# Half a rounding moved to VectorE, the second FFN piece's high products kept together, and the last output piece stored through two queues

## The chip, the cores and the metric

The kernel runs on one core of one Trainium2 chip. The metric is the device time of one execution in microseconds, taken as the median of several runs. The engines that matter here are TensorE (matrix products and transposes), VectorE and ScalarE (elementwise work), GpSimd (a few casts and fills) and SyncE, which issues nearly all DMA transfers from its own queue. The engines run their own instruction streams and meet only at semaphores.

## The reference

The input `x` has two batches of 64 tokens, 128 rows in all, with 1024 features. The context `ctx` has two batches of 1024 x 1024. Three residual blocks follow each other, each behind a layer norm:

- Cross product: the normed x and the context are both rounded to 8-bit steps (scale, zero point, clip to 0..255), and `x = x + q1 @ q2` per batch.
- Attention: 32 query heads share 8 key and value heads of width 32, with rotary embedding and a causal mask over 64 tokens; `x = x + attention @ Wo.T`.
- FFN: an int8 weight with a scale per output column, a bias, and a rank-16 correction: `x = x + n @ (qweight * scales).T + bias + 2 * (n @ lora_A.T) @ lora_B.T`.

All in float32; the output is 128 x 1024.

## The kernel before

Tokens lie on the 128 partitions. The contraction of 1024 is cut into eight k tiles of 128 (`KT`).

**The context.** SP issues nine loads for it at the start (L294 and L297): seven k tiles of 1 MB, each with both batches, and the last k tile in two halves of 512 columns (`LAST_PIECES`). Behind them in SP's queue stand the weights. Each tile is rounded to bytes as it lands: VectorE's `quantise` (L556 to L561) takes both batches of tiles 0 to 5 and batch 0 of tiles 6 and 7; ScalarE's `quantise_second` (L359 to L363) takes batch 1 of tile 6 in one instruction of 1024 columns (L366) and batch 1 of tile 7 in two halves. VectorE counts its roundings in `s_u8`, ScalarE in `s_u8a`. TensorE's `cross(k, j)` (L753 to L763) does six products for k tile k and column half j: three stationary operands (the two parts of a shift, and the rounded x) for each of two batches, which lie on two halves of the array's columns. In tiles 0 to 5 both halves follow each other. Then come two products that only keep TensorE going, and the last two tiles in the order tile 6 half 0, tile 7 half 0, tile 6 half 1, tile 7 half 1 (L771 to L777), with waits on both counters ahead of the first and of each half of tile 7. VectorE forms x1 from each half as it is done (L586), and the mean, the transposes and the projections follow. SP waits for the last roundings, too (L311 and L312), before it issues the loads of Wo, as these overwrite the context.

**The FFN.** The normed input is split into a high and a low part (`n_hi`, `n_lo`), and the output columns are cut into three pieces of 256, 512 and 256 columns (`OUT_PIECES`). `product(n, src, j, k0, k1)` (L956 to L966) does the products of part n, piece j and k tiles k0 to k1 - 1. Piece 0 carries lora_A's 32 columns beside its own. When piece 0 is done, ScalarE spreads lora_A's result (L439), TensorE transposes it (L982), ScalarE copies it (L444) and VectorE subtracts the copy to get its low part (L695). That is the stationary operand `lora` of two lora_B products (L988). The order on TensorE from the transpose's place on is written by hand:

```
            product(0, n_hi, 1, 0, 2)
            pe.wait_ge(s_dn, 1)
            nc.tensor.transpose(LDP[:, 0:P], dn4, ident).then_inc(s_ldT, 1)
            product(0, n_hi, 1, 2, 6)
            ...
            product(0, n_hi, 1, 6, KT)
            product(1, n_lo, 1, 0, KT)
```

Between the two last high calls stand the wait for `lora` and the two lora_B products. VectorE scales each finished piece out of the accumulator (`scaled`, L703), adds lora_B's two halves to the residual (`add_lora`, L718), and adds the two (`final`, L711), in the order scaled 0, add_lora 0 and 1, final 0, scaled 1, final 1, scaled 2, final 2.

**The stores.** SP waits for each piece's `s_fin` and issues its store of 128 rows (L318 to L320), then waits until all three have landed (L321). ScalarE's last instruction before the program's end is the copy at L444; its own DMA queue was used for two small loads at the very start (L326 and L327).

Of the kernel before, what the change touches and what calls it, by code (L numbers as in the profile page):

```python
# [13 lines left out]
P = 128  # L14
B, T, E = 2, 64, 1024
KT = E // P
# [32 lines left out]
LAST_PIECES = [slice(0, HALF), slice(HALF, E)]  # L49
OUT_PIECES = [(0, HALF // 2), (HALF // 2, HALF), (HALF + HALF // 2, HALF // 2)]  # L50
# [5 lines left out]
def unit(b, k):  # L56

    return k * B + b
# [9 lines left out]
def build(nc, x, ctx_in, ctx_last, params, consts, wk_in, wv_in, wq_in, wo_in, qwT, aT, bT, bias, scales, out):  # L68
    with ExitStack() as es:
# [3 lines left out]
        def sem(name):  # L73
            return es.enter_context(nc.semaphore(name))

        def at(name, address, shape, dt):

            return nc.alloc_sbuf_tensor_at(name, shape, dt, offset=address)
# [62 lines left out]
        n_hi, n_lo = (at(name, raw_at + 4 * (late_at + (2 + j) * E), [P, KT, P], F32R)  # L141
                      for j, name in enumerate(("n_hi", "n_lo")))
# [14 lines left out]
        outs = att[:, 0:E]  # L157
# [30 lines left out]
        s_out = sem("out_stored")  # L188
# [19 lines left out]
        s_u8 = sem("ctx_rounded")  # L208
        s_u8a = sem("last_ctx_rounded_by_scalar")
# [45 lines left out]
        s_xl, s_ff, s_t, s_fin = sem("x2_plus_lora"), sem("ffn_done"), sem("scaled_ready"), sem("final_ready")  # L255
# [8 lines left out]
        def ctx_words(b, k, cols):  # L264

            width = cols.stop - cols.start
            at0 = unit(b, k) * E + cols.start if k < KT - 1 else unit(0, k) * E + B * cols.start + b * width
            return raw[:, at0:at0 + width]
# [19 lines left out]
        @block.sync  # L288
        def _(sp):
            sp.dma_start(xs[:, :], x).then_inc(s_x, 16)  # L290
            raw_v = raw[:, :].rearrange("p (k b n) -> p k b n", k=KT, b=B)
            last_words = raw[:, B * (KT - 1) * E:]
            for k in range(KT - 1):
                sp.dma_start(raw_v[:, k], ctx_in[k]).then_inc(s_ctx[k], 16)  # L294
            for j, cols in enumerate(LAST_PIECES):
                c0, c1 = B * cols.start, B * cols.stop
                sp.dma_start(last_words[:, c0:c1], ctx_last[:, c0:c1]).then_inc(s_ctx[KT - 1 + j], 16)  # L297
            sp.dma_start(cst[:, P:C_ALL], consts[:, P:C_ALL]).then_inc(s_tabs, 16)
            sp.dma_start(wk[:, :, :], wk_in).then_inc(s_wk, 16)

            for c in range(4):
                h, kk = divmod(c, 2)
                ks = slice(4 * kk, 4 * kk + 4)
                sp.dma_start(wq[:, h, ks, :], wq_in[c]).then_inc(s_wq[c], 16)
                if c == 0:
                    sp.dma_start(aTs[:, :, :], aT.rearrange("p (k n) -> p k n", k=KT)).then_inc(s_aT, 16)
                    sp.dma_start(bTs[:, :], bT).then_inc(s_bT, 16)
                if c == 1:
                    sp.dma_start(wv[:, :, :], wv_in).then_inc(s_wv, 16)

            sp.wait_ge(s_u8, B * (KT - 2) + 1 + len(LAST_PIECES))  # L311
            sp.wait_ge(s_u8a, 1 + len(LAST_PIECES))  # L312
            for c in range(4):
                sp.dma_start(wo[:, 2 * c:2 * c + 2, :], wo_in[c]).then_inc(s_wo[c], 16)
            sp.dma_start(qw_words, qwT.rearrange("(k p) n -> p k n", p=P)).then_inc(s_qw, 16)
            sp.dma_start(bia, bias.partition_broadcast(P)).then_inc(s_bia, 16)
            sp.dma_start(scl, scales.partition_broadcast(P)).then_inc(s_scl, 16)
            for j, (at0, n) in enumerate(OUT_PIECES):  # L318
                sp.wait_ge(s_fin, j + 1)
                sp.dma_start(out[:, at0:at0 + n], outs[:, at0:at0 + n]).then_inc(s_out, 16)  # L320
            sp.wait_ge(s_out, 16 * len(OUT_PIECES))  # L321


        @block.scalar
        def _(act):
# [33 lines left out]
            def quantise_second(k, cols):  # L359

                u = unit(1, k)
                nc.scalar.activation(ctx_bytes[:, u * E:(u + 1) * E, 0][:, cols], ctx_words(1, k, cols),  # L362
                                     ACT.Identity, scale=sc[:, 1:2], bias=par[:, Z2:Z2 + 1]).then_inc(s_u8a, 1)  # L363

            act.wait_ge(s_ctx[KT - 2], 16)
            quantise_second(KT - 2, slice(0, E))  # L366
            for j, cols in enumerate(LAST_PIECES):
                act.wait_ge(s_ctx[KT - 1 + j], 16)
                quantise_second(KT - 1, cols)
# [72 lines left out]
            deviation(2)  # L442
            act.wait_ge(s_ldT, 1)
            nc.scalar.activation(lora[:, :], LDP[:, 0:P], ACT.Copy, scale=LORA_SCALE).then_inc(s_lh, 1)  # L444


        @block.gpsimd
# [25 lines left out]
        def _(dve):  # L473
# [82 lines left out]
            def quantise(b, k, cols):  # L556

                u = unit(b, k)
                to = ctx_bytes[:, u * E:(u + 1) * E, 0]
                nc.vector.tensor_scalar(to[:, cols], ctx_words(b, k, cols), sc[:, 1:2], par[:, Z2:Z2 + 1],  # L560
                                        ALU.mult, ALU.add).then_inc(s_u8, 1)  # L561
# [6 lines left out]
            for k in range(KT - 1):  # L568
                dve.wait_ge(s_ctx[k], 16)
                if k == 1:  # L570

                    dve.wait_ge(s_q1, 1)
                    nc.vector.tensor_scalar(rowsum[:, 1:2], rowsum[:, 0:1], sc[:, 6:7], sc[:, 7:8],  # L573
                                            ALU.mult, ALU.add).then_inc(s_row, 1)
                if k % 2 == 0:
                    dve.wait_ge(s_fill[k // 2], 1)
                for b in range(B if k < KT - 2 else 1):
                    quantise(b, k, slice(0, E))
            for j, cols in enumerate(LAST_PIECES):
                dve.wait_ge(s_ctx[KT - 1 + j], 16)  # L580
                quantise(0, KT - 1, cols)
# [150 lines left out]
        def _(pe):  # L732
            def keep_warm(n, spare):

                for _ in range(n):
                    nc.tensor.matmul(spare[:, 0:HALF], warmb[:, 0:P], warmb[:, :], start=True, stop=True)  # L736
# [16 lines left out]
            def cross(k, j):  # L753

                c0, c1 = LAST_PIECES[j].start, LAST_PIECES[j].stop
                for n, lhsT in enumerate((lambda toks: shift_parts[:, 0, :], lambda toks: shift_parts[:, 1, :],
                                          lambda toks: q1T[:, k, toks])):
                    for b in range(B):
                        toks = slice(b * T, (b + 1) * T)
                        at0 = unit(b, k) * E  # L760
                        last = nc.tensor.matmul(XP[j][toks, 0:c1 - c0], lhsT(toks), ctxq[:, at0 + c0:at0 + c1],  # L761
                                                start=(k == 0 and n == 0), stop=(k == KT - 1 and n == 2))
                if k == KT - 1:  # L763
                    last.then_inc(s_xp, 1)
# [3 lines left out]
                for j in range(len(LAST_PIECES)):  # L768
                    cross(k, j)
            keep_warm(WARM_0, bank[6])  # L770
            pe.wait_ge(s_u8, B * (KT - 2) + 1)  # L771
            pe.wait_ge(s_u8a, 1)
            for j in range(len(LAST_PIECES)):
                cross(KT - 2, j)
                pe.wait_ge(s_u8, B * (KT - 2) + 2 + j)
                pe.wait_ge(s_u8a, 2 + j)
                cross(KT - 1, j)  # L777
            pe.wait_ge(s_cst, 16)
# [178 lines left out]
            def product(n, src, j, k0, k1):  # L957

                at0, cols = OUT_PIECES[j]
                first = at0 if j == 0 else at0 + A_COLS  # L960
                width = cols + A_COLS if j == 0 else cols
                for k in range(k0, k1):
                    last = nc.tensor.matmul(FFP[j][:, 0:width], src[:, k, :], qwa[:, k, first:first + width],  # L963
                                            start=(n == 0 and k == 0), stop=(n == 1 and k == KT - 1))
                if n == 1 and k1 == KT:
                    last.then_inc(s_ff, 1)  # L966
# [13 lines left out]
            product(0, n_hi, 1, 0, 2)  # L980
            pe.wait_ge(s_dn, 1)
            nc.tensor.transpose(LDP[:, 0:P], dn4, ident).then_inc(s_ldT, 1)  # L982
            product(0, n_hi, 1, 2, 6)

            pe.wait_ge(s_bF, 2)
            pe.wait_ge(s_lora, 1)
            for h, cols in halves():
                nc.tensor.matmul(LUP[h][:, :], lora[:, :], bF[:, cols], start=True, stop=True).then_inc(s_lu, 1)  # L988
            product(0, n_hi, 1, 6, KT)
            product(1, n_lo, 1, 0, KT)  # L990
            product(0, n_hi, 2, 0, KT)
            product(1, n_lo, 2, 0, KT)
# [66 lines left out]
```

## Time and profile before

| | us |
|---|---|
| median of 3 runs | 88.11 (88.07 to 88.12) |
| the profiled execution | 87.89 |
| its span, first to last instruction | 86.1 |
| TensorE busy | 72.9 (85%) |
| VectorE busy | 54.1 (63%) |
| ScalarE busy | 32.1 (37%) |
| GpSimd busy | 23.1 (27%) |

The span is cut into busy times of engines and into a chain: from the last instruction back, at each step to what released it. The busy times overlap each other; the chain does not. The DMA engines are busy at 9 tenths or more from the second to the twenty-sixth of forty slices of the span, with the context and the weights, then nearly idle until the output. TensorE's granted clock is at its full level in all slices.

### The profile page before, as it was taken

The numbers are of one execution on the slowest core, as the hardware profiler recorded it, in microseconds if no ns is written. First come the engines' busy times: TensorE is split into PE (matmuls) and PEld (weight loads), VectorE is DVE, ScalarE is ACT, GpSimd is POOL, SyncE is SP. The second block draws the span as 40 slices with busy tenths as digits, with TensorE's granted clock in tenths as the row PEclk, the third lists the DMA queues.
The fourth block names the chain that finished last, engine by engine and source line by source line (L and its number), as shares of the span: only waits on it lengthen the run. The fifth ranks groups of instructions, "written<-read, shape, count | busy, mean of one in ns | idle before, by whom it ended". The sixth has DMA issues, their size and how long they took to land.

```text
span 86.1 us, 1357 instructions
## 1 busy us (share of the span) xinstructions
PE 72.9 (85%) x534; PEld 43.7 (51%) x535; DVE 54.1 (63%) x113; ACT 32.1 (37%) x56; POOL 23.1 (27%) x17
## 2 busy tenths in 40 slices
PE   0019659977799999999999999999899999999950
PEld 0003135332253885446866555466478648786840
DVE  4488999997467456005306994898953428658670
ACT  2400360000671980001069649752649703460000
POOL 7990039900000006990000000079910000000000
PEclk9999999999999999999999999999999999999999
DMA  3899999999999999999999999920000000000122
GB/s 30 313 395 423 434 426 423 426 423 411 411 423 426 375 436 426 407 423 407 415 421 409 417 383 358 401 101 11 0 0 0 8 0 0 0 0 0 61 81 102
DMA packets 5878, 22.83 MB, mean 265 GB/s; under 512 B 624, under 2 KB 2288, under 8 KB 4208
## 3 DMA queue, kind: packets, MB, share of 16 engines
q1 hardware_dynamic: 5584, 22.68, 66.0%
q10 hardware_dynamic: 288, 0.07, 0.4%
q8 instruction: 4, 0.07, 0.3%
q14 instruction: 2, 0.02, 0.1%
HBM read 22.22 MB, written 0.52 MB: 264 GB/s over the span
## 4 chain that ended last, share of the span: by engine, by line
PE 63%; DMA 21%; DVE 6%; SPq 4%; ACT 2%; issue 1%; ACTq 0%
PE bank L795 25%; DMA raw<-ctx_dram 21%; PE bank L869 13%; PE bank L963 9%; PE bank L761 3%; SPq L294 3%; PE bank L822 2%; PE bank L833 2%; DVE ctxq L632 2%; DVE rmax L630 2%; ACT ctxq L362 1%; PE bank L846 1%; PE bank L789 1%; PE bank L811 1%; PE bank L854 1%
## 5 line engine op out<-in xcount | busy, mean ns | idle before, releaser
L869 PE MATMUL bank<-raw,turned 128*128 128x512 f32 (+2 forms) x48 | 15.3, 455 | 0.0
L795 PE MATMUL bank<-wq,nT 128*128 128x512 f32 x32 | 14.9, 599 | 0.0
L560 DVE TENSOR_SCALAR ctxq<-raw,sc,par 128x1024 uint8<-128x1024 f32 (+1 forms) x15 | 12.3, 870 | 2.7 <-DMA raw<-ctx_dram 1.4
L761 PE MATMUL bank<-ctxq,shift_parts 128*64 128x512 f16 x64 | 9.8, 384 | 2.0 <-DVE ctxq L560 1.2
L736 PE MATMUL bank<-warmb 128*128 128x512 bf16 x17 | 6.2, 510 | 6.2 <-DVE stats L526 6.0
L869 PEld LDWEIGHTS bank<-raw,turned 128*128 128x128 f32 x48 | 8.6, 190 | 4.6 <-issue 4.0
L795 PEld LDWEIGHTS bank<-wq,nT 128*128 128x128 f32 x32 | 5.7, 190 | 5.1 <-issue 4.7
L453 POOL TENSOR_SCALAR x0r<-xs,rowsum 128x1024 f32<-128x1024 f32 x1 | 5.1, 5132 | 5.6 <-DVE rowsum L573 5.6
L761 PEld LDWEIGHTS bank<-ctxq,shift_parts 128*64 128x64 f16 x64 | 3.1, 109 | 7.0 <-DVE ctxq L560 4.2
L362 ACT ACTIVATE ctxq<-raw,par,sc 128x512 uint8<-128x512 f32 (+1 forms) x3 | 2.9, 960 | 9.8 <-DMA raw<-ctx_dram 9.3
L736 PEld LDWEIGHTS bank<-warmb 128*128 128x128 bf16 x18 | 1.8, 118 | 9.1 <-issue 8.8
L761 PE MATMUL bank<-ctxq,q1T 128*64 128x512 f16 x32 | 6.2, 379 | 0.0
L469 POOL CAST qwa<-raw 128x2048 fp32r<-128x2048 int8 x3 | 5.6, 1897 | 0.0
L630 DVE TENSOR_REDUCE rmax<-bank 128x8 f32<-128x512 f32 x4 | 2.7, 686 | 4.5 <-PE bank L822 4.5
L605 DVE TENSOR_TENSOR ctxq<-bank,rot_tab 128x512 f32<-128x512 f32 x2 | 1.4, 692 | 6.5 <-PE bank L795 6.5
L285 POOL MEMSET ctxq<- 128x2048 f32 x3 | 5.3, 1807 | 0.0
L455 POOL CAST bF<-bTs 128x1024 fp32r<-128x1024 f32 x1 | 1.0, 1039 | 15.7 <-DMA bTs<-bT_dram 15.7
L963 PE MATMUL bank<-qwa,n_hi 128*128 128x288 f32 (+2 forms) x24 | 5.2, 333 | 0.0
L463 POOL CAST qwa<-aTs 128x128 fp32r<-128x128 f32 x1 | 0.3, 296 | 17.5 <-issue 17.5
L459 POOL TENSOR_TENSOR bF<-bTs,bF 32x1024 fp32r<-32x1024 f32 x2 | 4.7, 2372 | 0.2
L963 PE MATMUL bank<-qwa,n_lo 128*128 128x288 f32 (+2 forms) x24 | 4.6, 326 | 0.0
L963 PEld LDWEIGHTS bank<-qwa,n_hi 128*128 128x128 f32 x24 | 3.7, 191 | 0.5 <-issue 0.3
(116 smaller groups left out, 116.2 us busy)
## 6 DMA issues: line engine op xcount, KB each, us to landing
raw<-ctx_dram SPq DMA_DIRECT2D x7, 1024.0 KB, 12.1
wq<-wq_dram SPq DMA_DIRECT2D x4, 1024.0 KB, 22.3
raw<-wo_dram SPq DMA_DIRECT2D x4, 1024.0 KB, 22.2
raw<-ctx_last_dram SPq DMA_DIRECT2D x2, 512.0 KB, 19.1
wk<-wk_dram SPq DMA_DIRECT2D x1, 1024.0 KB, 21.2
wv<-wv_dram SPq DMA_DIRECT2D x1, 1024.0 KB, 21.1
raw<-qwT_dram SPq DMA_DIRECT2D x1, 1024.0 KB, 21.5
xs<-x_dram SPq DMA_DIRECT2D x1, 512.0 KB, 3.9
```

The source lines that it names most:

```text
L285: engine.memset(words, HALF_FILL).then_inc(s_fill[c], 1)
L362: nc.scalar.activation(ctx_bytes[:, u * E:(u + 1) * E, 0][:, cols], ctx_words(1, k, cols), ACT.Identity, scale=sc[:, 1:2], bias=par[:, Z2: ...
L453: nc.gpsimd.tensor_scalar(x0r[:, :], xs[:, :], rowsum[:, 1:2], 0.0, ALU.add, ALU.add).then_inc(s_x0r, 1)
L459: nc.gpsimd.tensor_tensor(bF[rows, :], bTs[rows, :], bF[rows, :], ALU.subtract).then_inc(s_bF, 1)
L469: nc.gpsimd.tensor_copy(*wide(piece)).then_inc(s_qwf, 1)
L560: nc.vector.tensor_scalar(to[:, cols], ctx_words(b, k, cols), sc[:, 1:2], par[:, Z2:Z2 + 1], ALU.mult, ALU.add).then_inc(s_u8, 1)
L630: nc.vector.tensor_reduce(top, s4, AX.X, ALU.max).then_inc(s_max, 1)
L736: nc.tensor.matmul(spare[:, 0:HALF], warmb[:, 0:P], warmb[:, :], start=True, stop=True)
L761: last = nc.tensor.matmul(XP[j][toks, 0:c1 - c0], lhsT(toks), ctxq[:, at0 + c0:at0 + c1], start=(k == 0 and n == 0), stop=(k == KT - 1 and ...
L795: last = nc.tensor.matmul(dst, nT[:, k, :], weight(k), start=(k == 0), stop=(k == KT - 1))
L869: last = nc.tensor.matmul(WOP[j][:, 0:n], cT[:, k, :], wo_row[:, k, row0:row0 + n], start=(k == 0), stop=(k == KT - 1))
L963: last = nc.tensor.matmul(FFP[j][:, 0:width], src[:, k, :], qwa[:, k, first:first + width], start=(n == 0 and k == 0), stop=(n == 1 and k ...
```

## The change

Three edits. Batch 1 of k tile 6 is rounded by two engines: ScalarE takes columns 0 to 511, VectorE columns 512 to 1023 behind its batch 0; the counts in the waits follow, and TensorE does both halves of tile 6 ahead of both halves of tile 7, each half of tile 6 with a wait of its own. All eight high products of the second FFN piece come ahead of the wait for `lora` and the lora_B products. The third output piece is stored as rows 0 to 63 by SP and rows 64 to 127 by ScalarE's queue; SP's last wait counts four transfers.

```diff
-            sp.wait_ge(s_u8, B * (KT - 2) + 1 + len(LAST_PIECES))
+            sp.wait_ge(s_u8, B * (KT - 1) + len(LAST_PIECES))
...
-                sp.dma_start(out[:, at0:at0 + n], outs[:, at0:at0 + n]).then_inc(s_out, 16)
-            sp.wait_ge(s_out, 16 * len(OUT_PIECES))
+                rows = slice(0, P if j < len(OUT_PIECES) - 1 else T)
+                sp.dma_start(out[rows, at0:at0 + n], outs[rows, at0:at0 + n]).then_inc(s_out, 16)
+            sp.wait_ge(s_out, 16 * (len(OUT_PIECES) + 1))
...
-            quantise_second(KT - 2, slice(0, E))
+            quantise_second(KT - 2, LAST_PIECES[0])
...
             nc.scalar.activation(lora[:, :], LDP[:, 0:P], ACT.Copy, scale=LORA_SCALE).then_inc(s_lh, 1)
+            at0, n = OUT_PIECES[-1]
+            act.wait_ge(s_fin, len(OUT_PIECES))
+            act.dma_start(out[T:P, at0:at0 + n], outs[T:P, at0:at0 + n]).then_inc(s_out, 16)
...
                 for b in range(B if k < KT - 2 else 1):
                     quantise(b, k, slice(0, E))
+            quantise(1, KT - 2, LAST_PIECES[1])
...
-            pe.wait_ge(s_u8, B * (KT - 2) + 1)
-            pe.wait_ge(s_u8a, 1)
             for j in range(len(LAST_PIECES)):
+                pe.wait_ge(s_u8, B * (KT - 2) + 1 + j)
+                pe.wait_ge(s_u8a, 1)
                 cross(KT - 2, j)
-                pe.wait_ge(s_u8, B * (KT - 2) + 2 + j)
+            for j in range(len(LAST_PIECES)):
+                pe.wait_ge(s_u8, B * (KT - 1) + 1 + j)
                 pe.wait_ge(s_u8a, 2 + j)
                 cross(KT - 1, j)
...
-            product(0, n_hi, 1, 2, 6)
+            product(0, n_hi, 1, 2, KT)
...
                 nc.tensor.matmul(LUP[h][:, :], lora[:, :], bF[:, cols], start=True, stop=True).then_inc(s_lu, 1)
-            product(0, n_hi, 1, 6, KT)
             product(1, n_lo, 1, 0, KT)
```

## Rows read from the trace of the kernel before

**Rows 1.** The page, part 4: share of the span by engine.

```profile
PE 63%; DMA 21%; DVE 6%; SPq 4%; ACT 2%; issue 1%; ACTq 0%
```

**Rows 2.** The chain in order of time: start, length in us, what.

```profile
22.26 1.25 ACT ctxq L362
...
23.65 2.96 PE bank L761 x24
...
78.01 0.10 issue
```

**Rows 3.** Timeline 20 to 33 us: start, us, engine, line, operation, [idle before, releaser].

```profile
19.71 1.54 DVE L560 TENSOR_SCALAR ctxq<-raw,sc,par 128x1024 uint8<-128x1024 f32 x2 [0.49 <-DMA raw<-ctx_dram]
...
22.20 0.82 DVE L560 TENSOR_SCALAR ctxq<-raw,sc,par 128x1024 uint8<-128x1024 f32 x1 [0.94 <-DMA raw<-ctx_dram]
22.26 2.04 ACT L362 ACTIVATE ctxq<-raw,par,sc 128x1024 uint8<-128x1024 f32 x2 [9.29 <-DMA raw<-ctx_dram]
...
23.48 0.55 DVE L560 TENSOR_SCALAR ctxq<-raw,sc,par 128x512 uint8<-128x512 f32 x1 [0.47 <-DMA raw<-ctx_last_dram]
...
24.79 0.82 ACT L362 ACTIVATE ctxq<-raw,par,sc 128x512 uint8<-128x512 f32 x1 [0.49 <-DMA raw<-ctx_last_dram]
...
25.09 0.62 PE L761 MATMUL bank<-ctxq,shift_parts 128*64 128x512 f16 x4
...
25.39 0.75 DVE L586 SCALAR_TENSOR_TENSOR x<-bank,sc,x0r 128x512 f32<-128x512 f32 x1
...
25.52 0.41 PE L761 MATMUL bank<-ctxq,q1T 128*64 128x512 f16 x2
...
25.75 0.62 PE L761 MATMUL bank<-ctxq,shift_parts 128*64 128x512 f16 x4
```

**Rows 4.** Timeline 66 to 86.2 us, the stretch around lora_B.

```profile
76.84 1.17 PE L963 MATMUL bank<-qwa,n_hi 128*128 128x512 f32 x4
...
77.67 0.29 DVE L695 SCALAR_TENSOR_TENSOR lora<-bank,lora 64x128 fp32r<-64x128 f32 x1
...
78.11 0.69 PE L988 MATMUL bank<-bF,lora 128*128 128x512 f32 x2
...
78.64 0.62 PE L963 MATMUL bank<-qwa,n_hi 128*128 128x512 f32 x2
78.68 1.41 DVE L718 SCALAR_TENSOR_TENSOR turned<-bank,rs,turned 128x512 f32<-128x512 f32 x2 [0.20 <-PE bank L988]
...
79.10 2.00 PE L963 MATMUL bank<-qwa,n_lo 128*128 128x512 f32 x8
80.01 0.42 DVE L711 TENSOR_TENSOR ctxq<-ctxq,turned 128x256 f32<-128x256 f32 x1
...
80.94 1.11 PE L963 MATMUL bank<-qwa,n_hi 128*128 128x256 f32 x8
81.14 0.75 DVE L703 SCALAR_TENSOR_TENSOR ctxq<-bank,rs,raw 128x512 f32<-128x512 f32 x1 [0.72 <-PE bank L963]
```

**Rows 5.** Timeline from 83.9 us: the last store's issue.

```profile
84.01 0.33 SPq L320 DMA_DIRECT2D out_dram<-ctxq  x1
```

**Rows 6.** DMA issues: KB each, median us from issue to landing.

```profile
xs<-x_dram SPq DMA_DIRECT2D x1, 512.0 KB, 3.9
...
out_dram<-ctxq SPq DMA_DIRECT2D x2, 128.0 KB, 1.7
out_dram<-ctxq SPq DMA_DIRECT2D x1, 256.0 KB, 2.0
...
par<-params_dram ACTq DMA_DIRECT2D x1, 2.0 KB, 4.0
```

**Rows 7.** Stretch 84.83:85.36: engines idle; then clock, DMA busy share, GB/s.

```profile
84.83:85.36 0.53, 0.00 (x0) 0.00 (x0) 0.00 (x0) 0.00 (x0) 0.00 (x0) 1.00 0.73 247
```

**Rows 8.** Timeline 0.7 to 1.2 us: first issues of the two queues.

```profile
0.73 0.41 ACTq L326 DMA_DIRECT2D par<-params_dram  x1
...
0.73 0.39 SPq L290 DMA_DIRECT2D xs<-x_dram  x1
```

## Prediction

> **What bounds the kernel now.** I read the chain of waits first, then the timeline of the two stages that the change touches (the end of the context load, and the FFN), then the DMA table. The chain by engine [rows 1] is TensorE for 63% of the span and DMA for 21%: the kernel waits for the context to arrive, and from then on TensorE is the engine that the end hangs on, nearly without a break, until the last product; after it come VectorE's two operations on the last output piece and the last store. So an edit is worth time only if it makes the last context piece's products start earlier, closes a gap in TensorE's stream after that, or shortens the store.
>
> **Part A, the rounding of k tile 6.** ScalarE rounds all 1024 columns of batch 1 from 22.26, and the first product of tile 6 waits for it: the chain gives this rounding 1.25 us, and the products start at 23.65 [rows 2]. Read alone, that row promises a gain. A ScalarE rounding of 512 columns takes 0.82, at 24.79 [rows 3], so after the change the first half is there at 22.26 + 0.82 = 23.08 instead of 22.26 + 1.25 = 23.51, and tile 6's first products can start 0.43 earlier. But two more waits follow. The first half of tile 7 is rounded by ScalarE right behind (the row of 2.04 for two ends at 24.30; less 0.82 it began at 23.48, when VectorE too began on that piece, so its DMA set this, not ScalarE). The second half of tile 7 begins at 24.79 on both engines, released by its DMA, and ScalarE's 0.82 ends at 25.61. TensorE's last six context products begin at 25.75 [rows 3]. The 0.14 between is the same as between ScalarE's end of 23.51 and the product at 23.65, so the wait for ScalarE ended last there. TensorE's own pace would have allowed it at about the same time: of the six products before them four start at 25.09 and the other two at 25.52, so four take 0.43 and six 0.65, which gives 25.74. Nothing in the change moves the landing of the last half or its 0.82. So the start at 25.75 stays, and what tile 6 gains becomes a hole before it: products of tile 6 from 23.08 + 0.14 = 23.22 to 24.52 and of tile 7's first half to 25.17, then idle to 25.75. The cost of the added VectorE instruction: two full roundings take 1.54 where one takes 0.82, so they follow each other at 0.72 [rows 3]; the half, 0.55, then ends at 22.20 + 0.72 + 0.55 = 23.47, and the next one could not begin before its DMA, 23.48. It is covered with nothing to spare; if it were late by 0.1, that would be swallowed by the wait to 24.79. VectorE's first x1 operation at 25.39 waits for tile 7's first half, which TensorE now starts at 24.52 instead of 25.09 - 0.65 = 24.44, 0.08 later; the second x1 operation waits for the products from 25.75 in any case, so this is hidden too. SP's wait before the Wo loads asks for one more VectorE increment, but it is still the last roundings that satisfy it. A is 0.00, with bounds of -0.02 (TensorE's own pace) and +0.05.
>
> **Part B, the order around lora_B.** A regular row gives the pace: eight 512-column products start at 79.10 and the next group starts at 80.94, 1.84 / 8 = 0.230 each [rows 4]. The two products at 78.64 last 0.62 together, so one lasts 0.39 by the profile; the four high products that end at 76.84 + 1.17 = 78.01 had their last start at 77.62. From there to the first low product at 79.10 stand five starts (that high product, two of lora_B, two high ones): 1.48 us, where five at the regular pace take 1.15. So 0.33 is lost, though the chain names only 0.10 as "issue" [rows 2]: a product's record ends well after the next could have started, so the gap is to be counted from start to start. It is lost twice: lora is written by VectorE at 77.67 for 0.29, to 77.96, and TensorE, which could have gone on at 77.85, starts lora_B at 78.11 (0.26); and behind a weight load that could not run beside a product, the second and the following start come late (0.07). After the change two more high products stand ahead of the wait: starts at 77.85 and 78.08, and lora_B at 78.31. lora is there at 77.96, and nothing that it depends on moves (the transpose of lora_A's product, ScalarE's copy, VectorE's Newton steps all lie ahead of the reordered ones). The weight load for lora_B can run beside the product that starts at 78.08, and before, lora_B itself started 0.15 after lora was written (77.96 to 78.11), so the load is released by 78.1 in either order: just in time. B saves 0.33, from the next low product on to the last one. What was hidden behind: lora_B's results come 0.2 later (78.31 instead of 78.11). VectorE adds them from 78.68 on, 1.41 for both, then finishes piece 0 at 80.01 for 0.42, and has 0.72 of idle time before 81.14 [rows 4]. It would now start some 0.15 to 0.2 later and end piece 0 at 80.6, while the second piece's products are ready 0.33 earlier, at 80.81. 0.2 of the cover is left. Piece 0 is stored 0.15 later, which meets no other store. The saving then carries to the last product and through VectorE's last operations. B is -0.33 and at most -0.35; if the weight load stays exposed, it is -0.17 (0.07 as above, and 0.09 as behind the transpose, where the four high products lost 77.62 - 76.84 - 3 x 0.23).
>
> **Part C, the last store.** ScalarE issues the lower 64 rows, SP the upper 64, each 64 KB, both after the same VectorE increment; ScalarE has nothing left to do, and nothing is queued behind its wait but its end. SP issued the 128 KB store at 84.01 in 0.33, and a store of 128 KB lands 1.7 after its issue, the one of 256 KB 2.0 [rows 5, 6]. That is 1.4 + 0.3 per 128 KB, so 64 KB alone would land in 1.55: a gain of 0.15 at best. Against it stands the row of the stretch in which the last store's bytes moved: from 84.83 to 85.36 the 16 engines were busy for 0.73 of the time [rows 7]. The two halves put the same bytes on the same engines, so I take 0.00; this row is nearer than a line through two sizes. From above: the trace has one small transfer on ScalarE's queue that starts beside one of SP's, at 0.73 us; 2 KB landed after 4.0, while SP's 512 KB landed after 3.9 [rows 6, 8]. By the line above these would be 1.4 and 2.6, so both paid for the start of the program, and ScalarE's 1.3 more.
>
> The page "DMA: Bandwidth & Descriptors" of the Trainium skill, section "Rules for kernel authors", says of two transfers to disjoint partition halves: "Don't bother", since both halves spray over the same 16 engines. By that rule C is 0, by the line through the two sizes -0.15; the 0.73 busy share speaks for the rule.
>
> **The sum.** A 0.00, B -0.33, C 0.00. The profiled execution took 87.89 for a span of 86.1; 1.8 lie around it and do not change, so it would become 87.56. The median of the runs is 88.11, 0.22 above the profiled one; I put the same difference on the median: 88.11 - 0.33 = 87.78.
>
> **Rivals.**
> 1. The two issues go one after the other. The second half's descriptors are then issued 0.33 later (one issue's length), the last bytes land as much later, and B is given back: 88.11. For it: both issues have the same releaser, so they always collide. Against it: at 0.73 ScalarE's and SP's issues overlapped and took 0.41 and 0.39 [rows 8], neither twice as long as the other. Chance 0.12. The page "Perfetto Trace Analysis" of the Trainium skill, section "DMA Instruction — HWDGE", describes just this: a descriptor generator that an issuing engine locks for itself. The two rows at 0.73 do not show such a lock; by the page the last landing would come up to one issue later.
> 2. The wait still costs: TensorE holds at the wait, the weights of lora are not loaded beside a product, and B is only -0.17: 87.94. For it: the load is released at the very time that it is wanted. Against it: an event that came earlier than needed cannot hold a load. Chance 0.08.
> 3. Slower: ScalarE's queue, unused since the start, pays the 1.3 that its first transfer paid over SP's: 88.11 - 0.33 + 1.3 = 89.08. It decides from 0.5 on, where B is used up and the bound for slower is passed. For it: the only small transfer of that queue in the trace. Against it: that one stood at the start of everything, with 512 KB of x and the context on the same engines. Chance 0.05.
> 4. Part A is worth what the chain says, because the last half's start moves with it: 0.43 more, 87.35. Against it stands the DMA landing at 24.79. Chance 0.05.
>
> **How the numbers follow.** The forecast, 87.78, has 0.70, with its own range of 87.6 to 87.95. A measurement of this kernel tells 0.2%, 0.18 us, from no change: faster ends at 87.93, slower begins at 88.29. Faster: the forecast but for a few hundredths, rival 4, and a little of rival 2: 0.77. Same: rival 1, most of rival 2 and the forecast's upper edge: 0.17. Slower: rival 3 and a worse case of rival 1: 0.06. The range takes in C's gain of 0.15 with some 0.1 of spread below, and rivals 1 and 2 above: 87.5 to 88.13.
>
> **What would show it.** A: the last six context products still start about 0.14 after ScalarE's last rounding, with a hole of some 0.5 before them; if the second x1 operation came earlier with the same landing, A was mis-sized. B: from the first high product after the transpose to the first low one eight starts take about 1.93 instead of 2.26, without idle time at lora_B, and VectorE still has idle time before the second piece. C: two issues of about 0.33 or less side by side, and the landing 1.7 after them; if the landing is later than 1.9 or the busy stretch longer, rival 1 or 3 holds. The prediction is wrong if the last product does not end about 0.33 earlier against the x1 operation, or if the time from it to the end grows by more than 0.15.

## The result and the profile after

The changed kernel is slower: 88.42 us median against 88.08 for the kernel before, six runs each, a ratio of 1.0047 (95% interval 1.0036 to 1.0057). The forecast was 87.78 in a range of 87.5 to 88.13, and faster; both the time and the sign are wrong. The profiled execution took 88.38 with a span of 86.6.

Read in order of time, the trace after says which part did it. First the timeline of the context's end (start, us, engine, line, operation, idle before and releaser), the lines that answer to [rows 3]:

```profile
22.39 1.83 DVE L564 TENSOR_SCALAR ctxq<-raw,sc,par 128x1024 uint8<-128x1024 f32 x3 [0.95 <-DMA raw<-ctx_dram]
22.46 0.82 ACT L363 ACTIVATE ctxq<-raw,par,sc 128x512 uint8<-128x512 f32 x1 [9.31 <-DMA raw<-ctx_dram]
...
23.45 0.62 PE L766 MATMUL bank<-ctxq,shift_parts 128*64 128x512 f16 x4
...
24.77 0.60 PE L766 MATMUL bank<-ctxq,shift_parts 128*64 128x512 f16 x4
...
25.02 0.82 ACT L363 ACTIVATE ctxq<-raw,par,sc 128x512 uint8<-128x512 f32 x1 [0.53 <-DMA raw<-ctx_last_dram]
...
25.98 0.62 PE L766 MATMUL bank<-ctxq,shift_parts 128*64 128x512 f16 x4 [0.40 <-ACT ctxq L363]
```

Tile 6's products begin 0.99 after its rounding started (22.46 to 23.45), where they took 1.39 before (22.26 to 23.65). Then TensorE runs out of work, and the profile shows it idle for 0.40 until the last six products, which start at 25.98, 0.14 behind the end of ScalarE's last rounding (25.02 + 0.82 = 25.84), as before. The last piece landed 0.23 later here than in the execution profiled before (25.02 against 24.79).

Now the stretch around lora_B, which answers to [rows 4]:

```profile
77.05 1.63 PE L969 MATMUL bank<-qwa,n_hi 128*128 128x512 f32 x6
...
77.87 0.29 DVE L700 SCALAR_TENSOR_TENSOR lora<-bank,lora 64x128 fp32r<-64x128 f32 x1
...
78.29 0.41 PEld L994 LDWEIGHTS bank<-bF,lora 128*128 128x128 f32 x2
78.52 0.63 PE L994 MATMUL bank<-bF,lora 128*128 128x512 f32 x2
...
78.99 2.00 PE L969 MATMUL bank<-qwa,n_lo 128*128 128x512 f32 x8
79.03 1.41 DVE L723 SCALAR_TENSOR_TENSOR turned<-bank,rs,turned 128x512 f32<-128x512 f32 x2 [0.35 <-PE bank L994]
80.35 0.42 DVE L716 TENSOR_TENSOR ctxq<-ctxq,turned 128x256 f32<-128x256 f32 x1
...
80.83 1.11 PE L969 MATMUL bank<-qwa,n_hi 128*128 128x256 f32 x8
81.03 0.75 DVE L708 SCALAR_TENSOR_TENSOR ctxq<-bank,rs,raw 128x512 f32<-128x512 f32 x1 [0.26 <-PE bank L969]
```

From the first high product behind the transpose to the first low one it is 78.99 - 77.05 = 1.94 us; before it was 79.10 - 76.84 = 2.26. VectorE still sits idle for 0.26 before the second piece.

Last, the store: first the timeline from 83.8, which answers to [rows 5], then the DMA table, for [rows 6] (KB each, median us to landing), then three stretches, for [rows 7] (five engines' busy time, clock, DMA busy share, GB/s).

```profile
83.44 0.42 DVE L716 TENSOR_TENSOR ctxq<-ctxq,turned 128x256 f32<-128x256 f32 x1
83.89 0.54 SPq L321 DMA_DIRECT2D out_dram<-ctxq  x1
83.90 0.56 ACTq L448 DMA_DIRECT2D out_dram<-ctxq  x1
```

```profile
out_dram<-ctxq SPq DMA_DIRECT2D x1, 256.0 KB, 2.0
out_dram<-ctxq SPq DMA_DIRECT2D x1, 128.0 KB, 1.7
...
out_dram<-ctxq SPq DMA_DIRECT2D x1, 64.0 KB, 2.0
out_dram<-ctxq ACTq DMA_DIRECT2D x1, 64.0 KB, 2.3
```

```profile
84.45:85.09 0.64, 0.00 (x0) 0.00 (x0) 0.00 (x0) 0.00 (x0) 0.00 (x0) 1.00 0.00 0
85.09:85.38 0.29, 0.00 (x0) 0.00 (x0) 0.00 (x0) 0.00 (x0) 0.00 (x0) 1.00 0.80 191
85.38:85.82 0.44, 0.00 (x0) 0.00 (x0) 0.00 (x0) 0.00 (x0) 0.00 (x0) 1.00 0.70 172
```

Each half takes longer to issue than the whole did (0.54 and 0.56 against 0.33) and lands later (2.0 and 2.3 against 1.7). The first bytes move 1.20 after the issue, where they moved 0.83 after it before (84.01 to 84.83 in [rows 5, 7]), and the stretch with bytes is 0.73 long instead of 0.53: ScalarE's first bytes move at 85.38, 0.29 behind SP's.

So from mark to mark:

| mark | before | after | stage, after less before |
|---|---|---|---|
| ScalarE's last rounding starts | 24.79 | 25.02 | +0.23 |
| first high product behind the transpose | 76.84 | 77.05 | -0.02 |
| last store issued | 84.01 | 83.89 | -0.33 |
| end of span | 86.1 | 86.6 | +0.6 |

The second stage shows part A at nothing, the third part B as forecast, the last part C, which was forecast at nothing. The first stage ends with a landing; the experiments say that it is no part of the change.

### The profile page after: what moved, and what is told of

It reads as the page before. It is cut to its first block, busy times and chain, and to the rows that moved or that the text cites. A ratio compares the mean times of both kernels' runs of the same rounds, so it can differ in the third digit from the quotient of the medians.

```text
span 86.6 us, 1361 instructions
## 1 busy us (share of the span) xinstructions
PE 73.9 (85%) x535; PEld 44.5 (51%) x535; DVE 54.5 (63%) x114; ACT 31.7 (37%) x56; POOL 23.2 (27%) x17
## 4 chain that ended last, share of the span: by engine, by line
PE 60%; DMA 23%; DVE 6%; SPq 5%; ACT 2%; issue 1%
PE bank L801 24%; DMA raw<-ctx_last_dram 23%; PE bank L875 13%; PE bank L969 9%; SPq L294 4%; PE bank L828 2%; PE bank L839 2%; DVE ctxq L637 2%; DVE rmax L635 2%; PE bank L852 1%; PE bank L795 1%; PE bank L817 1%; PE bank L860 1%; PE bank L885 1%; PE bank L766 1%
## 5 line engine op out<-in xcount | busy, mean ns | idle before, releaser
L741 PE MATMUL bank<-warmb 128*128 128x512 bf16 x18 | 7.1, 547 | 5.8 <-DVE stats L530 5.8
L363 ACT ACTIVATE ctxq<-raw,par,sc 128x512 uint8<-128x512 f32 x3 | 2.5, 817 | 10.2 <-DMA raw<-ctx_dram 9.3
```

## The experiments

All are changes of the kernel before. The first four were timed against it on one chip (23 runs, 87.99 median).

**Each part alone, and two of them.** The theory, read from the trace after: A is worth nothing, B saves 0.32, and the store costs 0.6. The rival: A costs the 0.23 of the later landing.

e1_round_only is part A as in the diff of the change, nothing else:

```diff
-            quantise_second(KT - 2, slice(0, E))
+            quantise_second(KT - 2, LAST_PIECES[0])
...
+            quantise(1, KT - 2, LAST_PIECES[1])
```

> The kernel before with part A alone (the split rounding of k tile 6 and the order of the context products). Theory: A is worth nothing, because the last six context products start 0.14 us after ScalarE's last rounding, which its DMA sets; within 0.05 of before, so about 88.1. The later start of that rounding in the profile of the changed kernel (25.02 instead of 24.79) is then a difference of the landing from one execution to the next. Rival: the new order itself delays the landing or the last rounding, and A costs the 0.23 us by which that rounding began later: about 88.3.

Measured: 87.99, ratio 1.0004 (0.9995 to 1.0014), -0.04 to +0.12 us.

```profile
24.89 0.82 ACT L362 ACTIVATE ctxq<-raw,par,sc 128x512 uint8<-128x512 f32 x1 [0.51 <-DMA raw<-ctx_last_dram]
...
25.85 0.62 PE L762 MATMUL bank<-ctxq,shift_parts 128*64 128x512 f16 x4 [0.38 <-ACT ctxq L362]
```

The last rounding began at 24.89, the products at 25.85, 0.14 behind its end. The same rounding began at 25.01 in e2 and 24.91 in e3, which do not have part A, and at 24.94 in e4, which has it. The landing differs by as much between executions, with or without A; the rival falls.

e2_order_only is part B alone:

```diff
-            product(0, n_hi, 1, 2, 6)
+            product(0, n_hi, 1, 2, KT)
...
-            product(0, n_hi, 1, 6, KT)
```

> The kernel before with part B alone (all eight high products of the second FFN piece ahead of lora_B's). Theory: eight starts from the first high product behind the transpose to the first low one take 1.94 us instead of 2.26, as in the changed kernel, nothing takes the gap's place, and the time falls by 0.32 to about 87.77. Rival: the later piece 0 of VectorE or its store gives it back: about 88.1.

Measured: 87.74, ratio 0.9973 (0.9964 to 0.9982), 0.16 to 0.32 us. In its timeline the eight starts take 78.98 - 77.05 = 1.93:

```profile
77.05 1.63 PE L963 MATMUL bank<-qwa,n_hi 128*128 128x512 f32 x6
...
78.98 2.01 PE L963 MATMUL bank<-qwa,n_lo 128*128 128x512 f32 x8
```

B alone is a gain, and nothing took its place.

e3_store_only is part C alone:

```diff
...
+                rows = slice(0, P if j < len(OUT_PIECES) - 1 else T)
+                sp.dma_start(out[rows, at0:at0 + n], outs[rows, at0:at0 + n]).then_inc(s_out, 16)
...
+            act.dma_start(out[T:P, at0:at0 + n], outs[T:P, at0:at0 + n]).then_inc(s_out, 16)
```

> The kernel before with part C alone (the last piece stored as two halves of 64 rows by two queues). Theory: ScalarE's half lands 2.3 us after its issue where the whole piece landed after 1.7, and the time grows by 0.6 to about 88.7. Rival, with A as the loss: the store costs only the 0.35 by which the changed kernel is slower plus the 0.32 that B saves less 0.23 of A, 0.4 to 0.45: about 88.5.

Measured: 88.57, ratio 1.0066 (1.0051 to 1.0080), 0.45 to 0.70 us. The two halves took as long to issue as in the changed kernel and landed after 2.1 and 2.3. The store is the loss.

```profile
84.11 0.54 SPq L321 DMA_DIRECT2D out_dram<-ctxq  x1
84.11 0.56 ACTq L448 DMA_DIRECT2D out_dram<-ctxq  x1
```

e4_round_order is A and B without C, that is the changed kernel with the store of before:

```diff
...
-                rows = slice(0, P if j < len(OUT_PIECES) - 1 else T)
-                sp.dma_start(out[rows, at0:at0 + n], outs[rows, at0:at0 + n]).then_inc(s_out, 16)
...
-            act.dma_start(out[T:P, at0:at0 + n], outs[T:P, at0:at0 + n]).then_inc(s_out, 16)
```

> The changed kernel without part C: A and B, one store of the last piece by SP. Theory: A nothing, B -0.32: about 87.77, the same as B alone and clearly faster than before. Rival: with A costing 0.23 it would be about 88.0.

Measured: 87.67, ratio 0.9962 (0.9950 to 0.9975). This version is faster than the kernel before, which the changed kernel is not. The ratios of A, B and C alone multiply to 1.0004 x 0.9973 x 1.0066 = 1.0043, inside the interval of the whole change: the parts add up.

**Why the store costs.** Three causes were considered: the collision of two issues, the shape of the halves, and ScalarE's queue. Four kernels, timed beside 17 runs of the kernel before (88.07):

```diff
e5_store_columns: two queues, halves of 128 columns, all 128 rows each
+                n = n if j < len(OUT_PIECES) - 1 else n // 2
...
+            act.dma_start(out[:, at0 + n // 2:at0 + n], outs[:, at0 + n // 2:at0 + n]).then_inc(s_out, 16)
e6_halves_one_queue: the halves of 64 rows, both from SP
...
+                halves_of = [slice(0, P)] if j < len(OUT_PIECES) - 1 else [slice(0, T), slice(T, P)]
+                for rows in halves_of:
+                    sp.dma_start(out[rows, at0:at0 + n], outs[rows, at0:at0 + n]).then_inc(s_out, 16)
...
e7_store_by_act: the whole piece from ScalarE's queue
...
+                if j < len(OUT_PIECES) - 1:
+                    sp.dma_start(out[:, at0:at0 + n], outs[:, at0:at0 + n]).then_inc(s_out, 16)
...
+            act.dma_start(out[:, at0:at0 + n], outs[:, at0:at0 + n]).then_inc(s_out, 16)
e8_half_alone: only rows 0 to 63, from SP
...
+                rows = slice(0, P if j < len(OUT_PIECES) - 1 else T)
+                sp.dma_start(out[rows, at0:at0 + n], outs[rows, at0:at0 + n]).then_inc(s_out, 16)
```

> The kernel before, with the last piece stored by two queues as two halves of 128 columns, each of all 128 rows (rows of 512 B). Theory, collision: two issues with one releaser hold each other, whatever their shape; both issues take over 0.5 us instead of 0.33, ScalarE's half lands after 2.1 or later, and the kernel is 0.4 or more slower than before, about 88.5. Rival, shape: the loss comes from halves of 64 rows (their packets took 67 ns instead of 48 in the changed kernel); then the issues take 0.33, the landing is 1.7, and the time is that of before, 88.0.

Measured: 88.21, ratio 1.0022 (1.0011 to 1.0033). Issues of 0.33 and 0.37, landings after 1.7 and 1.9, and ScalarE's first bytes 0.19 behind SP's.

```profile
out_dram<-ctxq SPq DMA_DIRECT2D x1, 64.0 KB, 1.7
out_dram<-ctxq ACTq DMA_DIRECT2D x1, 64.0 KB, 1.9
```

Neither theory's number: two queues cost 0.2 here, not 0.4. The edit also halves the rows to 512 B; a store of such rows from one queue was not run, so the 0.2 is the price of both together.

> The kernel before, with the two halves of 64 rows of the last piece both issued by SP, one behind the other. Theory, collision: each issue takes 0.33 or less, the second starts as the first ends, and the last landing comes about one issue later than before: 0.3 slower, 88.3. Rival, shape: each issue of 64 rows takes 0.54 by itself, and the last landing is 0.6 later or more, 88.6 or above.

Measured: 89.07, ratio 1.0123 (1.0107 to 1.0139). Without a second queue each half still takes over 0.5 to issue; the two issues together last 1.18. Issues over 0.5 need no collision; they come with the shape.

```profile
84.27 1.18 SPq L322 DMA_DIRECT2D out_dram<-ctxq  x2
```

> The kernel before, with the whole last piece of 128 rows stored by ScalarE's queue instead of SP's. Theory, collision: alone, ScalarE's queue is as good as SP's; issue 0.33, landing 1.7, time as before, 88.0. Rival, slow queue: ScalarE's queue has its own price, as its first transfer of the program seemed to have; it lands after 2.0 to 2.3, and the time is 88.3 to 88.6.

Measured: 88.07, ratio 1.0004 (0.9994 to 1.0015), issue 0.35, landing 1.7. By itself ScalarE's queue is as good as SP's, within 0.13 us.

> The kernel before, with only rows 0 to 63 of the last piece stored, by SP; the other 64 rows are left out of the output. Theory, collision: a store of 64 rows alone is no slower to issue than one of 128, 0.33 or less, and lands after 1.55 to 1.7; time at or up to 0.15 below before, 87.85 to 88.0. Rival, shape: its issue takes 0.54 and its packets 67 ns, and it lands after 1.9 or more: 88.2.

Measured: 88.33, ratio 1.0042 (1.0026 to 1.0058). Half the bytes, alone on the engines, land later than all of them:

```profile
84.11 0.54 SPq L321 DMA_DIRECT2D out_dram<-ctxq  x1
```

```profile
out_dram<-ctxq SPq DMA_DIRECT2D x1, 128.0 KB, 1.7
...
out_dram<-ctxq SPq DMA_DIRECT2D x1, 64.0 KB, 2.0
```

The collision theory, with which I had begun, falls as the only cause: the long issues and the late first byte come with a half of 64 rows even when it is alone.

**What of the shape.** Each stores only some rows of the last piece, by SP, and leaves out the rest of it. The edit is one slice, here e9's; the others have `slice(0, 96)` (e10), `slice(0, 80)` (e11), `slice(0, 32)` (e12), `slice(0, 48)` (e15), and `slice(0, 64)` with half the columns (e14):

```diff
-                sp.dma_start(out[:, at0:at0 + n], outs[:, at0:at0 + n]).then_inc(s_out, 16)
+                rows = slice(0, P) if j < len(OUT_PIECES) - 1 else slice(32, 96)
+                sp.dma_start(out[rows, at0:at0 + n], outs[rows, at0:at0 + n]).then_inc(s_out, 16)
```

> The kernel before, with only rows 32 to 95 of the last piece stored, by SP; the other 64 rows are left out of the output. Theory, count: a store of 64 rows is slow to issue and slow per packet wherever its rows lie; issue 0.54, landing 2.0, time like the store of rows 0 to 63 alone, 0.3 to 0.4 over before. Rival, place: packets took 66 ns because rows 0 to 63 lie in one half of the partitions; rows from both halves bring the packets back to 47 ns, and the landing to 1.7 to 1.9.

> The kernel before, with only rows 0 to 95 of the last piece stored, by SP; rows 96 to 127 are left out of the output. Theory, count: only the full 128 rows get the short issue, so 96 rows take 0.5 or more to issue and land after 2.0 or later, though they are three quarters of the bytes; time 0.3 or more over before, 88.4. Rival: the cost falls with the rows that are missing, so 96 rows lie halfway, issue 0.4 to 0.45 and landing 1.85, 88.25.

> The kernel before, with only rows 0 to 79 of the last piece stored, by SP; the other 48 rows are left out of the output. 64 rows took 0.54 and 0.62 to issue, 96 rows 0.35 and 128 rows 0.33. If fewer rows are slower below some count, 80 rows may fall on either side, 0.35 or over 0.5, with nothing between; if the cost rises as rows go missing, 80 rows take 0.4 to 0.5.

> The kernel before, with only rows 0 to 31 of the last piece stored, by SP; the other 96 rows are left out of the output. If fewer rows are slower to issue, 32 rows take 0.55 or more, and land no sooner than 64 rows did, after 2.0; if 64 is a case by itself, 32 rows take 0.35 and land after 1.5 to 1.7.

> The kernel before, with only rows 0 to 63 and the first 128 columns of the last piece stored (64 rows of 512 B); the rest of the piece is left out of the output. Theory, the count: issue 0.54, first bytes late, as with 64 rows of 1 KB. Rival, count and row length together: issue 0.35.

> The kernel before, with only rows 0 to 47 of the last piece stored; the other 80 rows are left out of the output. Theory, 64 is a case by itself: issue 0.35, landing 1.5 to 1.6. Rival, a band of counts around 64 is slow: issue over 0.5, landing about 2.0.

Measured (first bytes: from the issue's start to the first packet of the store in the trace; packet: mean time of one; end: from the issue's start to the end of the span):

| rows | issue | first bytes | packet, ns | landing | end | ratio, or time beside before |
|---|---|---|---|---|---|---|
| 0 to 31 (e12) | 0.34 | 0.84 | 59 | 1.5 | 1.89 | 87.86 beside 87.87, one run each |
| 0 to 47 (e15) | 0.34 | 0.84 | 56 | 1.6 | 1.99 | 88.50, one run, beside 88.00 |
| 0 to 63 (e8) | 0.54 | 1.20 | 66 | 2.0 | 2.39 | 1.0042 (1.0026 to 1.0058) |
| 32 to 95 (e9) | 0.62 | 1.28 | 47 | 2.0 | 2.35 | 1.0031 (1.0022 to 1.0041) |
| 0 to 63 of 512 B (e14) | 0.54 | 1.20 | 32 | 1.9 | 2.26 | 88.25, one run, beside 88.00 |
| 0 to 79 (e11) | 0.35 | 0.85 | 58 | 1.6 | 2.04 | 87.95 beside 87.87, one run each |
| 0 to 95 (e10) | 0.35 | 0.84 | 57 | 1.7 | 2.09 | 1.0002 (0.9993 to 1.0012) |
| 0 to 127 (before) | 0.33 | 0.83 | 48 | 1.7 | 2.09 | 1 |

e15's run is 0.50 longer than before, but not through its store. The context landed late in it: ScalarE's last rounding began at 25.55, in all other traces between 24.79 and 25.07. From the store's issue to the end it took less than before.

The issue rows of e9 and of e10, then the DMA rows of e12 and of e15:

```profile
84.23 0.62 SPq L321 DMA_DIRECT2D out_dram<-ctxq  x1
```

```profile
84.14 0.35 SPq L321 DMA_DIRECT2D out_dram<-ctxq  x1
```

```profile
out_dram<-ctxq SPq DMA_DIRECT2D x1, 32.0 KB, 1.5
```

```profile
out_dram<-ctxq SPq DMA_DIRECT2D x1, 48.0 KB, 1.6
```

For e9 each theory held by half, for e10 both fell, and the other four came out as one of the two said. For 64 rows the packet time depends on their place (66 ns for rows 0 to 63, 47 for 32 to 95), but the shorter packets did not bring the landing forward. The count sets the issue, yet not as "only all 128 are fast", nor as a slope: of the six counts tried, 32, 48, 80, 96 and 128 rows are fast, and 64 alone is slow, at two places and two row lengths. Counts nearer to 64 than 48 and 80 were not run, so it may be a narrow band. Why 64, the runs do not say; I leave it open.

**The split without 64 rows.** Is there a cost of the split beside the count?

```diff
...
+                rows = slice(0, P if j < len(OUT_PIECES) - 1 else 80)
+                sp.dma_start(out[rows, at0:at0 + n], outs[rows, at0:at0 + n]).then_inc(s_out, 16)
...
+            act.dma_start(out[80:P, at0:at0 + n], outs[80:P, at0:at0 + n]).then_inc(s_out, 16)
```

> The kernel before, with the last piece stored by two queues as rows 0 to 79 (SP) and 80 to 127 (ScalarE). Theory, the count of 64: without a half of 64 rows both issues take about 0.35, and only the collision of two queues is left, as with the two halves of columns: 0.2 slower than before, about 88.2, ScalarE's part landing after 1.9. Rival, the split itself: issues of 0.5 or more and a landing of 2.2 to 2.3, 0.5 to 0.6 slower, like the halves of 64 rows.

Measured: 88.38 beside 88.00, ratio 1.0036 (1.0024 to 1.0049), 0.21 to 0.43 us.

```profile
84.12 0.35 SPq L321 DMA_DIRECT2D out_dram<-ctxq  x1
84.13 0.38 ACTq L448 DMA_DIRECT2D out_dram<-ctxq  x1
```

```profile
out_dram<-ctxq SPq DMA_DIRECT2D x1, 80.0 KB, 1.8
out_dram<-ctxq ACTq DMA_DIRECT2D x1, 48.0 KB, 2.0
```

The issues are short again, as the count says, but ScalarE's 48 rows land after 2.0, where 48 rows alone took 1.6 (e15; those were rows 0 to 47 from SP, and rows 80 to 127 alone were not run). In the packets its first bytes move 0.29 after SP's, though the issues began together. So C's 0.58 us (0.0066 x 88) is about 0.3 for the split over two queues (0.21 to 0.43) and the rest for the count of 64. The packets of e3 give the same sum: its first byte moves 0.37 later than before (1.20 behind the issue against 0.83), ScalarE's first byte 0.29 behind that, and ScalarE's half then takes 0.44 where the whole piece took 0.52, in all 0.37 + 0.29 - 0.08 = 0.58.

## Why the prediction was wrong

**What bounds the kernel: right.** TensorE's chain and the store behind it set the end; a shorter chain (e2) and a longer store (e3) both moved the time.

**Part A, 0.00: right.** Measured 0.04 (-0.04 to 0.12; e1). The working holds: the landing of the last half and ScalarE's 0.82 come last, and what tile 6 gained, 1.39 - 0.99 = 0.40 (forecast 0.43), became a hole. From start to start, in the trace after, tile 7's first six products would be followed at 24.77 + 0.65 = 25.42 and are followed at 25.98, a hole of 0.56 where the forecast's times give 0.58; the profile's idle 0.40 is shorter because it begins at the end of a record. The chain's row of 1.25 us was on the chain and yet worth nothing: before, too, the last six products waited for ScalarE's last rounding.

**Part B, -0.33: right.** The eight starts went from 2.26 to 1.94, with e2 at 1.93, as counted from start to start; the chain's 0.10 of "issue" would have been a third of it. The weight load came in time: lora was there at 77.87 + 0.29 = 78.16, its load began at 78.29, and lora_B followed the sixth high product at 78.52. VectorE's cover was 0.26 instead of the 0.2 expected. The time alone gives 0.24 (0.16 to 0.32; e2), a little less than forecast, with part A beside it 0.33 (0.22 to 0.44; e4).

**Part C, 0.00: this step failed.** It should have been +0.58 (0.45 to 0.70; e3), and that alone turns -0.33 into +0.25; with e2's -0.24 for B it is +0.34, the difference of the medians (88.42 against 88.08). Three things in it were wrong.

- "That is 1.4 + 0.3 per 128 KB, so 64 KB alone would land in 1.55": 64 KB in 64 rows landed after 2.0 (e8). The line went through two stores that both had 128 rows; it knew bytes and no shape. For 32 or 48 rows it nearly holds (1.475 and 1.51 by the line, 1.5 and 1.6 measured), for 64 rows it does not.
- "The two halves put the same bytes on the same engines, so I take 0.00": the row of the busy engines was about 0.53 us in the middle of the store's 1.7. Of the loss, 0.37 came ahead of that stretch, in 1.20 instead of 0.83 until the first byte, and 0.2 in it, since ScalarE's bytes began 0.29 behind SP's. A row on throughput was taken to bound a latency.
- The range let C go up by 0.35 at most. The only row of that queue beside another pointed to more (2 KB landing after 4.0, beside SP's 512 KB after 3.9), and I called it the start of the program. e7 shows that ScalarE's queue itself is blameless; what the row had in common with the changed kernel was two queues issuing together, which costs 0.2 to 0.3 here (e5, e13). What made up the rest of that row's 1.3, no run shows.

**The rivals.** Rival 1, the issues one after the other, had the place right and the sign of C, at a chance of 0.12; its time, 88.11, was still 0.31 short. Its mechanism is half right: in e5 the two issues lasted 0.33 and 0.37 side by side, but ScalarE's bytes began 0.19 after SP's. The rows at 0.73 us, with which I argued against it, showed the length of issues, and that is not where the delay stands. The page "Perfetto Trace Analysis" of the Trainium skill, section "DMA Instruction — HWDGE", puts the wait for the descriptor generator's lock inside the reported issue; in e5 the second issue's record is longer by 0.04 only, so the record does not show a whole issue's wait. Rival 3, a slow ScalarE queue, is refuted by e7; rival 2 by B's 1.93; rival 4 by e1.

The rule "Don't bother" of "DMA: Bandwidth & Descriptors" (Trainium skill, "Rules for kernel authors"), which says that two transfers to disjoint partition halves serialize and advises one transfer, agrees with these runs: a split of the rows over two queues cost 0.58 or 0.32 us (e3, e13). That the rule makes C 0 was my reading; it puts no time on the split.

## What to carry to other kernels

A short final store is a latency, so price a change to it by rows of the same shape (rows, queue, neighbours), and if the trace has none, keep the range wide on the slow side. Count TensorE's gaps from start to start. A long entry on the chain is worth only the distance to the next wait, so ask what would be late next.

## What was not expected of the hardware

Of the six counts of rows tried, a store of 64 rows took 0.54 to 0.62 us to issue and moved its first byte after 1.20 to 1.28; 32, 48, 80, 96 and 128 rows took 0.33 to 0.35 and 0.83 to 0.85. 64 rows of 512 B did the same (0.54 and 1.20). Packets of 1 KB took 66 ns when all 64 rows lay in partitions 0 to 63 and 47 ns for rows 32 to 95.
